# Attention stage of a two-layer model: three slots for q, k and V, an unrolled pass order, and another split of the PSUM banks

## The diff under test

q, kT, V and shift_rows get three slots instead of two, so that quad g uses slot g % 3. The load of quad g+2 is issued during quad g (quads 0 and 1 at the start), where before the load of quad g+1 was issued during quad g. The loop is written out on every engine. ps_s and ps_a get three banks each, ps_o and ps_l one each. Tiles of the next quad begin at job 3 instead of 7, and the division of the last half of a quad comes ahead of job 4 of the next instead of job 6. The functions that are not shown below change in their indices only. The stage's weights for later are loaded during quad 6 instead of quad 7.

```diff
-    NS, NA, NO = 2, 2, 2
+    NS, NA, NO = 3, 3, 1
     STEPS = [(half, k) for half in range(NCH) for k in range(TT * (half + 1))]
     JOBS = len(STEPS) * HG
     TILES = [(h, t, 0) for h in range(HG) for t in range(TT)]
     TILES += [(h, t, part) for h in range(HG) for t in range(TT, NQT) for part in range(2)]
     N_LOW = HG * TT
     TURN_AT = 2
-    FROM, TO = 7, 46
-    TOP_0 = Z + 8 * 16
+    FROM, TO, NORM_AT = 3, 46, 4
+    NQ, QUADS = 3, NHG * B
     ROW_JOBS = (N_LOW, len(TILES) + 1)
+    RING = len(TILES) + len(ROW_JOBS)
...
-        q = s.sb("q", [K_ALL, B, HG, L])
-        kT = s.sb("kT", [K_ALL, B, HG, L])
-        v_rows = s.sb("v_rows", [P, B, NQT, P])
+        q = s.sb("q", [K_ALL, NQ, HG, L])
+        kT = s.sb("kT", [K_ALL, NQ, HG, L])
+        v_rows = s.sb("v_rows", [P, NQ, NQT, P])
...
-        shift_rows = s.sb("shift_rows", [2 * HG, B, NCH, CH])
+        shift_rows = s.sb("shift_rows", [2 * HG, NQ, NCH, CH])
...
+        def slot(g):
+
+            return g % NQ, g // NQ + 1
...
+        def bank(g, r):
+
+            return (g * RING + r) % NA
...
+            def load(g):
+                c, b = g // B, g % B
+                n_buf, part = slot(g)[0], slice(b * L, (b + 1) * L)
+
+                if g >= NQ:
+                    sp.wait_ge(s_full, Z + (g - NQ + 1) * JOBS)
                 for h in range(HG):
                     for dst, name, parts in ((q, "s_q", (0, 0, 1)), (kT, "s_k", (0, 1, 0))):
                         for n, which in enumerate(parts):
+                            sp.dma_start(dst[n * HD:(n + 1) * HD, n_buf, h, :],
+                                         a[name][c, which, h * HD:(h + 1) * HD, part]).then_inc(qk_in[n_buf][h], 16)
+
+                if g >= NQ:
+                    sp.wait_ge(pv_ok, Z + (g - NQ + 1) * len(STEPS) * 2)
+                sp.dma_start(v_rows[:, n_buf, :, :], a["s_v"][part, c * P:(c + 1) * P].rearrange(
+                    "(t p) n -> p t n", p=P)).then_inc(v_in[n_buf], 16)
+
...
-            def quad(c, b, before, after):
-                g = c * B + b
-                place_rows(c, b, 1)
-                if after:
-
-                    s.hold(sp, s_full, Z + g * JOBS)
-                    load(*after)
-
-                    s.hold(sp, pv_ok, Z + g * len(STEPS) * 2)
-                    load_v(*after)
-                else:
+            def quad(g):
+                place_rows(g, 1)
+                if g + 2 < QUADS:
+                    load(g + 2)
+                elif g + 2 == QUADS:
                     for w, name in late_weights:
                         sp.dma_start(w[:, :, :], a[name].rearrange("(k p) n -> p k n", p=P)).then_inc(w_in, 16)
-                if before:
-                    store(*before)
-                if after:
-                    place_rows(*after, 0)
+                if g > 0:
+                    store(g - 1)
+                if g + 1 < QUADS:
+                    place_rows(g + 1, 0)
 
             sp.dma_start(mask[:, :], a["c_mask"][:, L - CH:L]).then_inc(consts, 16)
             sp.dma_start(ident[:, :], a["c_ident"]).then_inc(consts, 16)
-            load(0, 0)
-            load_v(0, 0)
-            place_rows(0, 0, 0)
-            over_quads(sp, quad)
-            store(NHG - 1, 1)
+            load(0)
+            load(1)
+            place_rows(0, 0)
+            for g in range(QUADS):
+                quad(g)
+            store(QUADS - 1)
...
             def ring_free(g, r):
 
-                if r >= 2 and r - 2 not in ROW_JOBS:
-                    j = r - 2 - (r - 2 > N_LOW)
-                    pe.wait_ge(top_ok, TOP_0 + g * len(TILES) + j + 1)
-                elif r >= 2:
-                    pe.wait_ge(rows_ok, Z + g * NCH + 1)
-                elif r == 0:
-                    pe.wait_ge(top_ok, TOP_0 + g * len(TILES))
+                if g * RING + r < NA:
+                    return
+                g, r = divmod(g * RING + r - NA, RING)
+                if r in ROW_JOBS:
+                    pe.wait_ge(rows_ok, Z + g * NCH + ROW_JOBS.index(r) + 1)
                 else:
-                    pe.wait_ge(rows_ok, Z + g * NCH)
-
-            def tile(c, b, j):
+                    pe.wait_ge(top_ok, Z + g * len(TILES) + r - (r > N_LOW) + 1)
...
-            def weigh(c, b, step, sums):
+            def weigh(g, step, sums):
+                b, loads = slot(g)
                 half, kb = STEPS[step]
                 lo, hi = span(step)
-                g = c * B + b
                 if kb == 0:
                     pe.wait_ge(norm_ok, Z + g * NCH + half + 1)
                 if step == 0:
-                    pe.wait_ge(v_in[b], Z + (c + 1) * 16)
+                    pe.wait_ge(v_in[b], Z + loads * 16)
                 pe.wait_ge(exp_ok, Z + NS + g * JOBS + (step + 1) * HG)
                 for h in range(HG):
                     r = slice(h * HD, (h + 1) * HD)
-                    dst = (ps_l if sums else ps_o)[r, half, lo:hi]
+                    dst = (ps_l if sums else ps_o)[r, half % NO, lo:hi]
                     last = nc.tensor.matmul(dst, ones[:, :] if sums else v_rows[:, b, kb, r], p[:, step % 2, h, lo:hi],
...
-            def quad(c, b, before, after):
+            for g in range(QUADS):
+                n_buf, loads = slot(g)
                 for k in range(JOBS):
                     step, h = k // HG, k % HG
-                    if k == 0:
-                        pe.wait_ge(shift_in[b][0], Z + (c + 1) * HG * 16)
-                    if k == TT * HG:
-                        pe.wait_ge(shift_in[b][1], Z + (c + 1) * HG * 16)
-                    score(c, b, k)
+                    if k % (TT * HG) == 0 and k // (TT * HG) < NCH:
+                        pe.wait_ge(shift_in[n_buf][k // (TT * HG)], Z + loads * HG * 16)
+                    score(g, k)
                     if k == TURN_AT:
-                        turn_rows(c, b, 1)
-                    if after:
+                        turn_rows(g, 1)
+                    if g + 1 < QUADS:
                         for j in tiles_ahead(k):
                             if j == N_LOW:
-                                turn_rows(*after, 0)
-                            tile(*after, j)
-                    last = (c, b, step - 1) if step else before and (*before, len(STEPS) - 1)
-                    if last and h % 2:
-                        weigh(*last, h == 3)
-
-            over_quads(pe, quad)
+                                turn_rows(g + 1, 0)
+                            tile(g + 1, j)
+                    if h % 2 and step:
+                        weigh(g, step - 1, h == 3)
+                    elif h % 2 and g:
+                        weigh(g - 1, len(STEPS) - 1, h == 3)
             for sums in (False, True):
-                weigh(NHG - 1, 1, len(STEPS) - 1, sums)
+                weigh(QUADS - 1, len(STEPS) - 1, sums)
...
-            def normalise(c, b, half):
-                g = c * B + b
+            def normalise(g, half):
+                b = g % B
                 dve.wait_ge(pv_ok, Z + (g * len(STEPS) + (len(STEPS) if half else TT)) * 2)
                 dve.wait_ge(norm_ok, Z + NO + g * NCH + half)
-                nc.vector.transpose(sums[:, :], ps_l[:, half, :]).then_inc(turned_ok, 1)
+                nc.vector.transpose(sums[:, :], ps_l[:, half % NO, :]).then_inc(turned_ok, 1)
                 dve.wait_ge(turned_ok, Z + g * NCH + half + 1)
                 nc.vector.reciprocal(inv[:, :], sums[:, :].rearrange("p (n r) -> p n r", r=HD)[:, :, 0]).then_inc(inv_ok, 1)
                 dve.wait_ge(inv_ok, Z + g * NCH + half + 1)
                 nc.vector.transpose(rec[:, :], inv[:, :].unsqueeze(2).to_broadcast([P, CH // HD, HD])).then_inc(rec_ok, 1)
                 dve.wait_ge(rec_ok, Z + g * NCH + half + 1)
-                dve.wait_ge(o_out[b], Z + c * 16)
-                nc.vector.tensor_tensor(oT[:, b, half * CH:(half + 1) * CH], ps_o[:, half, :], rec[:, :], ALU.mult).then_inc(norm_ok, 1)
+                dve.wait_ge(o_out[b], Z + g // B * 16)
+                nc.vector.tensor_tensor(oT[:, b, half * CH:(half + 1) * CH], ps_o[:, half % NO, :], rec[:, :], ALU.mult).then_inc(norm_ok, 1)
 
             for j in range(len(TILES)):
                 if j == N_LOW:
-                    make_shift(0, 0, 0)
-                largest(0, 0, j)
-
-            def quad(c, b, before, after):
-                make_shift(c, b, 1)
+                    make_shift(0, 0)
+                largest(0, j)
+
+            for g in range(QUADS):
+                make_shift(g, 1)
                 for k in range(JOBS):
-                    if k == FROM - 1 and before:
-                        normalise(*before, 1)
-                    if after:
+                    if k == NORM_AT and g:
+                        normalise(g - 1, 1)
+                    if g + 1 < QUADS:
                         for j in tiles_ahead(k):
                             if j == N_LOW:
-                                make_shift(*after, 0)
```

(113 more changed lines are left out.)

## What the kernel has to compute

```python
def _L1_attn_ref(x, w_project, w_out):          # x: 2 x 1024 x 512, 16 heads of 32
    qkv = jnp.einsum('bsd,od->bso', x, w_project)
    qkv = qkv.reshape(b, s, 3, NUM_HEAD, HEAD_DIM)
    qkv = jnp.transpose(qkv, (2, 0, 3, 1, 4))
    q, k, v = (qkv[0], qkv[1], qkv[2])
    att = jnp.einsum('bhqd,bhkd->bhqk', q, k) / math.sqrt(HEAD_DIM)
    causal = jnp.triu(jnp.ones((s, s), dtype=bool), k=1)
    att = jnp.where(causal[None, None, :, :], jnp.float32(-1000000000.0), att)
    att = jax.nn.softmax(att, axis=-1)
    out = jnp.einsum('bhqk,bhkd->bhqd', att, v)
    out = jnp.transpose(out, (0, 2, 1, 3)).reshape(b, s, d)
    return jnp.einsum('bsd,od->bso', out, w_out)
```

## The kernel as it stood

| what | value |
|---|---|
| time before, median of 3 runs | 3238.14 us (3221.98 to 3238.84) |
| the profiled execution's own time | 3237.15 us |
| its span, first to last instruction | 3235.4 us |
| mean granted TensorE clock | 0.876 |
| PE busy over the span | 2385.3 us (74%) |
| DVE busy over the span | 1859.0 us (57%) |
| ACT busy over the span | 991.3 us (31%) |
| scores of the jobs (L1439), first to last start | 1988.2 to 2518.7 us |
| tiles (L1419), busy on PE, x384 | 169.6 us |
| scores (L1439), busy on PE, x384 | 167.9 us |

### One profiled run, no edit

The page is one execution under the profiler, slowest core; times in us unless marked ns, Lnnn a source line. Parts: engine busy times, 40 slices in busy tenths (PEclk is TensorE's granted clock), DMA queues, the critical chain, the costliest instruction groups (busy, mean ns, idle before and its releaser), DMA issues. The chain is left out here.

```text
span 3235.4 us, 33567 instructions
## 1 busy us (share of the span) xinstructions
PE 2385.3 (74%) x9729; PEld 1365.0 (42%) x9729; DVE 1859.0 (57%) x2341; ACT 991.3 (31%) x1419; POOL 970.1 (30%) x550
## 2 busy tenths in 40 slices
PE   7999466666666666580995986888879779439992
PEld 3444122222222222370662763333334567339992
DVE  5777599999999999755001434444444521324443
ACT  4455233233232332311110111333334221026661
POOL 1111276566666666203002001000000022133435
PEclk9999799899898998895997995788788879769996
DMA  3443677575675765447003344222232531268886
GB/s 139 154 154 142 217 224 212 178 238 167 215 216 159 227 204 182 155 156 264 21 19 144 145 181 111 96 92 92 92 98 91 206 115 41 95 213 286 276 277 241
DMA packets 245270, 528.80 MB, mean 163 GB/s; under 512 B 22725, under 2 KB 77141, under 8 KB 244533
## 3 DMA queue, kind: packets, MB, share of 16 engines
q1 hardware_dynamic: 233028, 486.23, 45.2%
q0 software_dynamic: 12144, 41.43, 3.4%
HBM read 367.75 MB, written 159.57 MB: 163 GB/s over the span
## 5 line engine op out<-in xcount | busy, mean ns | idle before, releaser
L596 POOL TENSOR_TENSOR scan_inp<-scan_du,scan_b_bc 128x1024 f32<-128x1024 f32 x256 | 601.1, 2351 | 373.8 <-DVE scan_h L611 313.2
L611 DVE TENSOR_TENSOR_SCAN scan_h<-scan_decay,scan_inp 128x1024 f32<-128x1024 f32 x256 | 582.1, 2279 | 36.5 <-POOL scan_inp L596 36.1
L673 PE MATMUL scan_ps_y<-scan_hc,scan_ident 128*128 128x512 f32 x1024 | 513.6, 625 | 76.2 <-DVE scan_y L623 76.2
L582 ACT ACTIVATE scan_decay<-scan_delta,scan_a_cur 128x1024 f32<-128x1024 f32 x256 | 286.2, 1118 | 639.6 <-DVE scan_h L611 639.6
L655 PE MATMUL scan_ps_c<-scan_cs,scan_sel 96*128 96x512 bf16 x512 | 160.5, 396 | 269.5 <-DVE scan_hc L635 236.8
L635 DVE TENSOR_TENSOR scan_hc<-scan_h,scan_ps_c 128x1024 f32<-128x1024 f32 x256 | 306.2, 1196 | 46.5 <-PE scan_ps_c L655 46.5
L673 PEld LDWEIGHTS scan_ps_y<-scan_hc,scan_ident 128*128 128x128 f32 x1024 | 203.2, 200 | 256.6 <-issue 137.3
L1517 ACT ACTIVATE att_p<-att_ps_s 128x512 f32<-128x512 f32 (+3 forms) x384 | 178.9, 489 | 364.4 <-PE att_ps_s L1442 235.3
L1419 PE MATMUL att_ps_a<-att_kT,att_q 96*128 96x512 f32 (+3 forms) x384 | 169.6, 479 | 111.2 <-DMA att_kT<-s_k 68.4
L1544 DVE CUSTOM_DVE_ANT_0 att_junk<-att_ps_a,att_mask 128x128 f32<-128x128 f32 (+3 forms) x256 | 122.7, 489 | 207.3 <-PE att_ps_a L1419 205.4
L655 PEld LDWEIGHTS scan_ps_c<-scan_cs,scan_sel 96*128 96x128 bf16 x512 | 34.3, 100 | 478.1 <-DVE scan_hc L635 422.1
(11 more groups left out here) (298 smaller groups left out, 4521.1 us busy)
## 6 DMA issues: line engine op xcount, KB each, us to landing
scan_b_bc<-s_b SPq DMA_DIRECT2D x256, 512.0 KB, 10.5
s_xs<-att_zeros POOLq DMA_DIRECT2D x31, 512.0 KB, 4.7
moe_xs<-s_xs SPq DMA_DIRECT2D x31, 512.0 KB, 5.7
moe_wgu<-in_wg SPq DMA_DIRECT2D x31, 512.0 KB, 4.2
moe_wgu<-in_wu SPq DMA_DIRECT2D x31, 512.0 KB, 5.1
moe_wd<-in_wd SPq DMA_DIRECT2D x31, 512.0 KB, 5.2
s_ys<-moe_y SPq DMA_DIRECT2D x31, 512.0 KB, 5.6
scan_cs<-s_c SPq DMA_DIRECT2D x48, 256.0 KB, 15.8
```

Source lines behind the costliest of these rows:

```text
L582: nc.scalar.activation(decay[:, n % RD, :], delta[:, b, :], ACT.Exp, scale=a_cur[:, b, n:n + 1]).then_inc(exp_ok, 1)
L596: nc.gpsimd.tensor_tensor(inp[:, n % R, :], du[:, b, :], b_bc[:, k, :], ALU.mult).then_inc(inp_ok, 1)
L611: nc.vector.tensor_tensor_scan(h[:, n % NH_, :], decay[:, n % RD, :], inp[:, n % R, :], 0.0, ALU.mult, ALU.add).then_inc(scan_ok, 1)
L673: last = nc.tensor.matmul(ps_y[:, half * 512:half * 512 + 512], ident[:, :], hc[:, n % R, half * 512:half * 512 + 512], start=(n == 0), st ...
```

## Expected

The prediction took TensorE to bound the kernel where the change acts, stretched by load waits and the half clock behind them. Its terms, 51 + 60 + 12 - 15 = 108 us, gave 3130 us, between 3098 and 3175 us.

## Timing with the edit

Faster: a run takes 3.5% less time than it did.

The changed kernel takes 3122.81 us (median of 4 runs, 3110.52 to 3133.26) against 3238.27 us: ratio 0.9654, 95% interval 0.9607 to 0.9700, so 112 us less by the ratio. The profiled execution took 3110.52 us, its span is 3108.8 us, and its mean granted clock 0.896 (before 0.876). The attention begins at 1942 us in the trace of before and at 1943 in that of after, and what follows its last division takes 713 and 715 us; the difference lies in the attention.

What follows compares the result with a forecast made beforehand.

Steps and rivals of the forecast that it cites:

- All 51 us of the load's waits go: First tile of the next quad: TensorE's 7 waits for q and k, 51.3 us, all vanish with loads issued earlier.
- The work behind each wait runs at half clock, and 60 us come back with the full clock: After each load wait: 20 to 24 us of work shrinks to about 14 per quad, 60 us over seven quads.
- The third banks hide 12 us of waits: Tiles waiting for a maximum to free their bank: a third bank hides perhaps a third of 37.2 us, 12 us.
- The single banks for O and the sums cost 15 us: First weighing of each half waits for the previous half's division: 16 divisions of 2.47 us expose some 15 us.
- The loop's absence adds nothing visible: Loop written out on every engine: expected to add nothing visible to the time.
- The clock stays low in the whole stage and the kernel gets slower: Division waits drop the clock to 0.50 throughout the stage: 18 us more in each of seven quads, about 3364 us; slower 0.03.

Runs made afterwards that it cites:

- the banks alone: Changed kernel with two slots, each load issued one quad ahead and tiles from job 7 as before; new bank counts and written-out loop kept: 3191.17 us, ratio 0.9853.

## Afterwards

### Why the kernel is 112 us faster, and which steps of the prediction held

The main cause is that q and k are loaded two quads ahead. With the loads and the start of the tiles changed and the loop written out, but the PSUM banks as before, the kernel took 3144.98 us against 3237.60 us; with the loop written out alone it took 3228.60 us. Between the two lie 2.56% or 83 us, and the 51.7 us that TensorE waited for q and k in seven quads are gone. Taken step by step, each in a kernel of its own, by differences of ratios times 3238 us. The last three columns are read from one trace of each kernel, over the seven quads with tiles woven in, which hold the same matmuls in all:

| step | ratio | us by the ratios | TensorE idle, us | TensorE busy, us | mean clock |
|---|---|---|---|---|---|
| loop written out | 1 to 0.9979 | -7 (1 to 12) | 86 to 76 | 408 to 403 | 0.80 to 0.81 |
| loads two quads ahead, tiles from job 3 | to 0.9723 | -83 (69 to 97) | to 34 | to 358 | to 0.92 |
| one bank each for O and the sums | to 0.9791 | +22 (6 to 38) | to 40 | to 372 | to 0.88 |
| third banks for the scores | to 0.9654 | -44 (26 to 62) | to 30 | to 337 | to 0.94 |

The order matters a little: with the late loads both bank changes together brought 41 us and with the early ones 22. Busy time for the same matmuls falls mainly when the clock rises; so in the traces 56 of 127 us are idle time that went, and 71 are work that ran faster.

- All 51 us of the load's waits go: held. They are gone from the trace, and idle time fell by 42 us in this step, since a new stop of 3 us per quad came with it: VectorE makes the next quad's rows only after the division, and TensorE waits for them, 19.6 us in all.
- The work behind each wait runs at half clock, and 60 us come back with the full clock: the mechanism held, and the size was too large. Busy time fell by 45 us in this step, and the step as a whole brought 83 us where the prediction has 51 + 60 = 111. Three things were missed. The long stretch at half clock was read from one quad; it stands in four of seven, 26 to 27 us of work each, and in the other three the clock was back after 4 to 5 us. The same work took 25.3 us at half clock and 19.5 us mostly at full clock, less than the factor of two, as the full-clock TensorE waited for VectorE. And the clock fell at the next stop, the division in mid-quad, instead, which took 1.9 of these 5.8 us back.
- The clock was also tried by itself. The kernel before with 44 added matmuls in the idle stretch ahead of the awaited tile, in six quads, kept the clock at 1.00 there in five of them. It took 3237.04 us against 3230.75 us, and the added matmuls outlast the waits by 15.0 us, so the higher clock was worth 12 us (4 to 20) by the whole kernel, and 24 us over the six quads of the traces. That holds for two banks, where VectorE holds a faster TensorE up. By the Trainium skill, "TensorE: Matmul & The Clock Gate", section "HAM oscillation — how this bites in real kernels", the throttled time times (1 - 1.2/2.4) is the penalty. Over the same six quads the mean clock rose from 0.80 of 423 us to 0.91 of 416 us, which is 169 and 75 us at half clock, and by that rule an estimated 47 us; the 12 to 24 us measured decide, and the rule is an upper bound here.
- What the tiles' earlier start, which fills jobs 3 to 6, has of the 83 us was not tried by itself. The prediction had no term for it. With it TensorE's waits for row maxima went from 22.4 to 13.2 us, and the 3 us stop came.
- The third banks hide 12 us of waits: the waits were sized right, the gain was much too small, 44 us measured. The kernel with two banks still had 10.5 us of these waits, and idle time fell by 9 us. The other 35 us of the traces are busy time, with the clock up from 0.88 to 0.94; the prediction booked no clock for this term. (An estimated 12 of them, half of what it is longer than the usual 10 us, come from one stretch of 34 us at half clock, which only this trace with two banks has.) The first quad's tiles ahead of the jobs, where TensorE and VectorE took turns, are 8 us shorter besides. Which of the two third banks (tiles or scores of the jobs) carries this was not separated.
- The single banks for O and the sums cost 15 us: held within the noise, 22 us measured (6 to 38), with 12.0 us of waits for the division in the trace.
- The loop's absence adds nothing visible: 7 us (1 to 12), small but there.
- The clock stays low in the whole stage and the kernel gets slower: did not happen; the mean clock over the woven quads rose from 0.80 to 0.94. But the reason given for it, that stops of 2 us had left the clock at 1.00 before, was misread. All three stops of 2.0 us that found the clock at 1.00 in the attention of the kernel before took it to 0.50 within 2 us. In the changed kernel it fell at all seven stops of 3 us, for 3 to 7 us each; 0.94 over 367 us is 44 us at half clock, 6 us a quad. That it came back so soon each time was not foreseen.

The total of 108 us, 3130 us predicted against 3122.81 us, came out near by luck, because the terms' errors cancelled: the loads and their clock 28 us too large; the third banks 32 us and the loop 7 us too small; and the single banks' price 7 us too small.

### What to carry to other kernels

Look at when a prefetch is issued, not only how deep it is. The load of the next quad stood behind the DMAs that place this quad's rows, and so its issue began just when TensorE came to the first tile (both at 2134.3 us in quad 2). TensorE then waited 8.0 us: 3.4 for the issue of the six DMAs that this tile needs, and 4.6 until they had landed. A third slot ended it. The issues, from those that place the rows:

```profile
2131.58 2.38 SPq L1344 DMA_DIRECT2D att_q<-att_shift_rows  x4
2134.33 1.32 SPq L1333 DMA_DIRECT2D att_q<-s_q  x3
2135.74 1.98 SPq L1333 DMA_DIRECT2D att_kT<-s_k  x3
```

When idle time is removed ahead of a half-clock stretch, look at that stretch in every pass, not in one; do not book the whole of it as gain, and find the next stop, where the clock may fall instead. Where two engines hand two buffers back and forth, their rows of waits understate what a third buffer brings: 10.5 us of waits went and the kernel was 44 us shorter, as the clock rose with them.

### What the runs showed of the hardware

- TensorE stops of 1.75 to 4.3 us, behind 6.15 us of dense matmuls, took the granted clock from 1.00 to 0.50 during the stop or within 2 us of its end, in five of five cases. So did the stops of 2.0 us in mid-quad of the kernel before (three of three) and those of 3 us in the changed kernel (seven of seven); its 1.5 us stops for the bank of O left it at 1.00 in four of six quads. In the kernel before the clock came back 4 to 27 us after TensorE had resumed. The Trainium skill, "TensorE: Matmul & The Clock Gate", says in its section "What's actually happening" that "the default state is throttled, and activity releases the throttle"; the traces agree.
- The clock stayed at 1.00 with all 16 DMA engines busy (1.03 of their share at 340 GB/s), and with TensorE kept busy it stayed there under the load that it had fallen under before. The load's traffic does not bring it down by itself.
- Runs of the changed kernel spread over 23 us (3110.52 to 3133.26), where the banks alone, with the loads as before, spread over 4 us. The four times go with the mean clock: 0.896, 0.891, 0.890 and 0.887 from the shortest to the longest. Why the clock differs between runs was not tried.
